# First expert stage of a vision tower: the shared expert's matmuls of two tiles spread over three iterations

**Profile.** One profiled execution on the slowest core, in us unless ns is written; L12 is line 12 of the kernel. 1 busy time (PEld: TensorE's weight loads), 2 busy tenths in 40 slices (PEclk: granted clock), 3 DMA queues, 4 the chain that ended last, 5 costly groups with the idle time before them and its releaser, 6 DMA issues. The chain is left out here.

```text
span 1567.9 us, 28803 instructions
## 1 busy us (share of the span) xinstructions
PE 1396.3 (89%) x9933; PEld 1107.4 (71%) x9957; DVE 848.0 (54%) x2168; ACT 678.5 (43%) x1508; POOL 546.7 (35%) x525
## 2 busy tenths in 40 slices
PE   0899889999999999999999856788998989999998
PEld 0899467888888888888888645566676655555675
DVE  7899536555555555555555424255445445454454
ACT  4566336554555555555544312234433424444100
POOL 3888411111111111101110016476567522222575
PEclk9999999999999999999999966898988999999999
DMA  8000599000000000000000015710110133333364
GB/s 224 1 1 2 180 385 347 0 0 0 0 0 0 0 0 0 0 0 0 0 0 1 1 56 107 155 44 31 38 44 28 44 108 107 104 104 102 119 214 149
DMA packets 71692, 105.75 MB, mean 67 GB/s; under 512 B 7824, under 2 KB 56144, under 8 KB 71360
## 3 DMA queue, kind: packets, MB, share of 16 engines
q1 hardware_dynamic: 57872, 69.80, 13.4%
q0 software_dynamic: 13744, 34.94, 8.2%
HBM read 48.79 MB, written 64.59 MB: 72 GB/s over the span
## 5 line engine op out<-in xcount | busy, mean ns | idle before, releaser
L978 ACT ACTIVATE prob<-scores,neg_max 128x257 f32<-128x257 f32 x256 | 119.5, 472 | 215.9 <-DVE neg_max L1075 215.4
L814 PE MATMUL bank<-qkv_input_hi,qk_weights_hi 128*128 128x256 f32 x512 | 160.7, 314 | 1.5 <-DVE qkv_input_lo L1133 1.5
L494 POOL TENSOR_TENSOR ln_pair<-ln_square 128x512 f32<-128x512 f32 (+1 forms) x33 | 42.7, 1293 | 331.5 <-ACT ln_square L516 331.3
L457 PE MATMUL s4d_acc<-mix,prod_re 128*128 128x128 f32 (+1 forms) x512 | 101.5, 281 | 52.5 <-DVE mix L421 44.6
L814 PE MATMUL bank<-qkv_input_hi,qk_weights_lo 128*128 128x256 f32 x512 | 145.4, 284 | 0.0
L814 PE MATMUL bank<-qkv_input_lo,qk_weights_hi 128*128 128x256 f32 x512 | 145.1, 283 | 0.0
L814 PEld LDWEIGHTS bank<-qkv_input_hi,qk_weights_hi 128*128 128x128 f32 x512 | 97.6, 191 | 32.0 <-issue 31.2
L564 POOL TENSOR_TENSOR ln_out<-ln_centred,ln_inv 128x1024 f32<-128x1024 f32 x16 | 37.9, 2372 | 232.2 <-PE bank L833 209.8
L457 PEld LDWEIGHTS s4d_acc<-mix,prod_re 128*128 128x128 f32 x512 | 79.4, 196 | 54.4 <-issue 44.6
L459 PE MATMUL s4d_acc<-mix,prod_im 128*128 128x128 f32 (+1 forms) x512 | 100.7, 279 | 0.0
L1075 DVE TENSOR_REDUCE neg_max<-scores 128x2 f32<-128x514 f32 x128 | 88.1, 689 | 22.5 <-PE scores L732 21.2
(11 more groups left out here) (309 smaller groups left out, 3733.5 us busy)
## 6 DMA issues: line engine op xcount, KB each, us to landing
expert_rows_by_region<-zeros SPq DMA_DIRECT2D x34, 1024.0 KB, 10.6
expert_rows<-expert_rows_by_region SPq DMA_DIRECT2D x72, 128.0 KB, 2.1
expert_out_by_tile<-expert_out POOLq DMA_DIRECT2D x72, 128.0 KB, 2.1
out<-store SPq DMA_DIRECT2D x32, 256.0 KB, 2.6
coef<-in_x SPq DMA_DIRECT2D x4, 1024.0 KB, 15.0
gate<-in_gate POOLq DMA_DIRECT2D x4, 704.0 KB, 10.7
up<-in_up POOLq DMA_DIRECT2D x4, 704.0 KB, 22.6
kept_normed<-normed_ring SPq DMA_DIRECT2D x5, 512.0 KB, 2.6
```

The source lines that it names most:

```text
L457: nc.tensor.matmul(out, prod_re[:, half, k].rearrange("p a b -> p (a b)"), moving, start=True, stop=False)
L494: nc.gpsimd.tensor_tensor(self.pair[:, :, 0:w], src[:, 0:2], src[:, 2:4], ALU.add).then_inc(self.pair_done, 1)
L814: ins = nc.tensor.matmul(proj[:, query, :], ws[:, which, k, cols], xs[:, k, :], start=(k == 0 and n == 0), stop=(k == KC - 1 and n == 2))
L978: nc.scalar.activation(prob[:, u % 2, hh, :], scores[:, u % 2, hh, 0:KEYS], ACT.Exp, bias=neg_max[:, u, hh:hh + 1], accum_out=denom[:, u, ...
```

**Timings so far.**

| what | value |
|---|---|
| time, median of 3 runs | 1576.56 us (1576.52 to 1579.55) |
| time of the profiled execution | 1569.82 us |
| its span | 1567.9 us |
| PE busy over the span | 1396.3 us (89%) |
| DVE busy over the span | 848.0 us (54%) |
| ACT busy over the span | 678.5 us (43%) |
| POOL busy over the span | 546.7 us (35%) |
| stretch 1033.27 to 1089.23 us (three iterations): PE, POOL busy | 48.53, 37.74 of 55.96 us |
| the same stretch: mean granted clock of TensorE | 0.94 |

**Task.**

```python
flat = layernorm(h).reshape(-1, 512)
g = flat @ shared_gate.T                       # 512 -> 352
u = flat @ shared_up.T
shared_out = sigmoid(g) * u @ shared_down.T    # 352 -> 512
weights = softmax(flat @ router_w.T)           # 8 experts
top_w, top_idx = top_k(weights, 2)
...                                            # the two chosen experts, in bfloat16
return h_plus_norm + shared_out + routed
```

**Change tried.** Iterations with t % 3 == 0 ("whole") now do items 1 and 2 and the projection of tile t; its item 0 is done at the end of the iteration before. Iterations with t % 3 == 1 ("split over two") do items 0, 1 and 2 of tile t, item 2 at their end, and the projection of that tile moves into the next iteration, which routes only. That iteration so has the projection of tile t - 1, ahead of the variance matmul, and item 0 of tile t + 1 at its end. Sigmoids, products and copies follow on ACT and DVE. The wait for the shared weights moves from the beginning of iteration 0 to the end of iteration -1. The matmuls themselves are the same.

```diff
@@ -1274,6 +1274,12 @@
     xs, ys, kept = scratch["rows"], scratch["routed"], scratch["normed"]
 
     BASE = HC * len(EARLY)
+
+    def whole(t):
+        return t in EARLY and t % 3 == 0
+
+    def split_over_two(t):
+        return t in EARLY and t % 3 == 1
 
     def width(t):
         return SEQS if t == SEQS else CHANNELS
@@ -1623,18 +1629,19 @@
                 ln.pe_mean(pe, 0)
                 ln.pe_variance(pe, 0)
                 for t in range(-1, TILES - 1):
-                    here, coming = t in EARLY, t + 2 < TILES
-                    if t == 0:
-                        pe.wait_ge(shared_in, 16 * 3)
-                    if here:
+                    coming = t + 2 < TILES
+                    if split_over_two(t):
                         gate_up(t, 0)
                     route(t + 1)
                     if coming:
                         ln.pe_mean(pe, t + 2, width(t + 2))
                     turn_rows(t + 1, 0, min(P, width(t + 1)))
-                    if here:
+                    if t in EARLY:
                         gate_up(t, 1)
+                    if whole(t):
                         gate_up(t, 2)
+                    if split_over_two(t - 1):
+                        project_down(t - 1)
                     if coming:
                         ln.pe_variance(pe, t + 2, width(t + 2))
                     places(t + 1)
@@ -1644,8 +1651,14 @@
                         pe.wait_ge(picked_done, TILES)
                         nc.tensor.matmul(rt[:, 0:EXPERTS], ones_b[:], running[:], start=True,
                                          stop=True).then_inc(counted, 1)
-                    if here:
+                    if whole(t):
                         project_down(t)
+                    if split_over_two(t):
+                        gate_up(t, 2)
+                    if t < 0:
+                        pe.wait_ge(shared_in, 16 * 3)
+                    if whole(t + 1):
+                        gate_up(t + 1, 0)
 
                 pe.wait_ge(table_done, 2)
                 pe.wait_ge(returned_done, 1)
@@ -1752,19 +1765,28 @@
                 ln.act_square(act, 0)
                 ln.act_rsqrt(act, 0)
                 for t in range(-1, TILES - 1):
-                    here, coming = t in EARLY, t + 2 < TILES
+                    coming = t + 2 < TILES
                     router_exp(t + 1)
                     if coming:
                         ln.act_square(act, t + 2, width(t + 2))
-                    if here:
-                        for item in range(HC):
-                            sigmoid(t, item)
+                    if split_over_two(t):
+                        sigmoid(t, 0)
+                    if t in EARLY:
+                        sigmoid(t, 1)
+                    if whole(t):
+                        sigmoid(t, 2)
                     if coming:
                         ln.act_rsqrt(act, t + 2, width(t + 2))
+                    if split_over_two(t - 1):
+                        store_base(t - 1)
                     if width(t + 1) > P:
                         store_rows(t + 1)
-                    if here:
+                    if whole(t):
                         store_base(t)
+                    if split_over_two(t):
+                        sigmoid(t, 2)
+                    if whole(t + 1):
+                        sigmoid(t + 1, 0)
 
                 for step in range(ROUTED_TILES + 2):
                     i = step
@@ -1918,22 +1940,27 @@
                 ln.dve_inv(dve, 0)
                 dve.wait_ge(routing_ready, 6)
                 for t in range(-1, TILES - 1):
-                    here, coming = t in EARLY, t + 2 < TILES
+                    coming = t + 2 < TILES
                     centre_logits(t + 1)
                     if coming:
                         ln.dve_centre(dve, tokens(t + 2), t + 2, width(t + 2))
                     store_rows(t + 1)
                     choose(t + 1)
-                    if here:
+                    if split_over_two(t):
                         hidden(t, 0)
+                    if t in EARLY:
                         hidden(t, 1)
                     if coming:
                         ln.dve_take_variance(dve, t + 2, width(t + 2))
-                    if here:
+                    if whole(t):
                         hidden(t, 2)
                     pick_places(t + 1)
                     if coming:
                         ln.dve_inv(dve, t + 2, width(t + 2))
+                    if split_over_two(t):
+                        hidden(t, 2)
+                    if whole(t + 1):
+                        hidden(t + 1, 0)
                 list_tiles()
 
                 for step in range(ROUTED_TILES + 2):
```

**Predicted.** PE bounds the first two iterations before, the layernorm chain the route-only one and, after, the split one. Three periods fall from 171.2 to 163.5 us, less clock falls (gain about 2.9 with one each): 1572 us, range 1567 to 1578.5.

**Effect.** The kernel now needs 0.70% more time.

The changed kernel takes 1584.54 us (median of 12 runs, 1579.10 to 1587.67), the kernel before 1572.8 us (median of 12 runs, 1568.25 to 1579.99). The ratio is 1.0070, 95% interval 1.0052 to 1.0088: slower by 11 to 12 us. The span of the profiled execution is 1583.1 us.

What follows compares the result with a forecast made beforehand.

Steps and rivals of the forecast that it cites:

- the three steps of the sum: Shared-expert stage, one period: whole iteration 21.84 us, split 15.4, route-only 17.3; together 54.5 against 55.96 or 57.64 before.
- the clock's term: Router matmuls behind two short idle stretches per period: a fall of the clock costs about 1.7 us, reducing the gain.
- two in each: Strongest way to the other side: two clock falls per period on PE-bound work, about 1578.5 us; slower by over 0.2% 0.10.
- One fall per period: Clock falling once in each of three periods: the gain shrinks to about 2.9 us.
- 7.7: Largest gain in us over the three periods where the change can act: 171.2 before, 163.5 after.
- expected nothing there: Last period, with a tile of 16 tokens: its short chain can't hide the projection, so no gain was expected.

**Why the prediction was wrong.**

**The main cause.** The low clock costs more after the change, because every fall of it now lies on work of TensorE that bounds the stage, and most falls there are long. Before, each full period of three iterations had a long fall, nearly 7 us at half the clock, in its route-only iteration (the last of the stage's four periods, whose last tile has 16 tokens, isn't a full one). That iteration waited for the layernorm chain anyway, so the fall cost 0.5 us (16.07 us, against 15.58 at full clock). In three of the four periods a short fall of about 3.3 us lay in the whole tile's iteration and cost 1.7 us (23.53 us against 21.84). After the change each period has two falls, and of the six in the three full periods four are long and cost 3.1 us each.

Over these three periods the clock cost 4.8 us before: they took 171.25 us, and 166.41 us at full clock, when the idle stretches were filled with matmuls whose result nobody reads. After the change it cost about 15.4 us: they took 177.07 us, against three times the 53.9 us that a period took at full clock with filling. That is 10.5 us more for the clock, and 4.7 us less for the order of work. Filling the changed kernel's idle stretches shortened the stage by 16.5 us and the kernel from 1584.5 to 1570.4 us; filling those of the kernel before shortened its stage by 8.1 us and the kernel from 1572.3 to 1567.3 us. The difference, 8.4 us, is nearly all of the 9.26 us by which the stage grew.

**At full clock, the three steps of the sum were right.** The prediction had 21.84 us for the iteration of a whole tile, 15.4 for the split one, bound by the layernorm chain, and 17.3 for the route-only one with the projection ahead of its variance matmul. With both idle stretches filled they took 21.84, 15.02 and 17.04 us.

**The step that failed is the clock's term, in number and in size.** The prediction said that a fall of the clock costs about 1.7 us, added one in each period, and held two in each for unlikely: 173 us for three periods. Two came in every period, one behind each idle stretch of 2.4 to 2.6 us, and three periods took 177.07 us. The 1.7 us were the price of a short fall, taken from the difference of two periods of the kernel before, one of which had such a fall in its whole tile's iteration and the other none. The long fall was in both of these periods, so the difference didn't show it. On work that bounds the stage the falls cost 1.5 to 3.1 us in the whole tile's iteration (23.33 to 24.95 us against 21.84) and 1.6 to 3.1 us in the route-only one (18.60 to 20.14 against 17.04).

TensorE runs at either 2.4 or 1.2 GHz; a mean of 0.89 over the 60.06 us of one period is 13.2 us at the lower level, and half of that, 6.6 us, is lost if PE bounds all of it. Measured were 6.2. The Trainium skill says the same ("TensorE: Matmul & The Clock Gate", Terms): the penalty is the time at the lower clock times one less its ratio. By that rule, the trace agrees where PE bounds the work, and not in the kernel before, where 10.4 us at the lower clock (0.91 over 57.64 us) cost 2.2 us and not 5.2.

**One fall per period was too few.** The prediction saw that two idle stretches stay, and took one fall as likely. The kernel before already had two in three of its four periods: the clock fell in an idle stretch of 5.54 us and, in three of four whole tiles' iterations, once more behind one of 0.96 to 1.34 us. After the change it fell behind every stretch of 2.4 and 2.6 us. With filling, where 0.47 or 0.48 us was left ahead of the route-only iteration, it fell behind two of four in one kernel and three of four in another. The Trainium skill ("TensorE: Matmul & The Clock Gate", HAM oscillation) names idle gaps beyond a certain length, followed by work that starts at the low clock, as a pattern that comes back in every round of a loop. By that rule falls in a loop with long gaps are expected, and the trace agrees on the repetition; on gaps as short as these the measurement decides.

**Two smaller slips.** By the prediction's own terms one fall per period leaves a gain of 2.6 us (7.7 less three times 1.7), not 2.9, and two make 173.7 us, not 173. And it counted from 1576.56 us, the median of 3 runs, where 12 runs gave 1572.8 us for the kernel before: it forecast 4.6 us less than its base, and 11.7 us more were measured.

**The last period isn't neutral.** The prediction expected nothing there. The projection stands in a route-only iteration whose next tile has 16 tokens; the iteration grew from 11.51 to 15.43 us, the whole tile's before it by 1.4 us, as its fall is now a long one, and the split one gave back 3.0: 2.3 us more in all. The end of the stage, where the last projection began at the low clock, added 1.7 us (20.96 us at a clock of 0.92, against 19.28 at 1.00).

**What was ruled out.** ACT has 22 more table loads in the changed kernel, 11 for the sigmoids and 11 for the router's exponential. The timeline of ACT between a split and a route-only iteration of the changed kernel shows where they lie:

```profile
1132.26 1.28 ACT L1744 ACT_TABLE_LOAD   x1
1133.55 0.38 ACT L1744 ACTIVATE sig_shared<-gate_up 96x256 f32<-96x256 f32 x1
1133.95 1.28 ACT L1750 ACT_TABLE_LOAD   x1
1138.46 0.22 ACT L1750 ACTIVATE router_logits<-router_logits 128x16 f32<-128x16 f32 x1 [3.22 <-DVE router_logits L1833]
```

The table for the router's exponential is back at 1135.23 us, 3.2 us before ACT gets the logits. With PE's order put back and only the whole tile's early sigmoids and products left, and with them 12 of the 22 loads, the stage took 318.75 us, where it took 318.61 before the change. And all 22 are in the changed kernel with filling, whose periods took 53.9 us at full clock.

Each moved piece by itself was no better: with the projection alone moved the kernel took 1601.83 us (the split iteration 17.45 us, with 6.69 us of idle time in one stretch), and with item 2 alone moved, the projection following it at once, 1586.16 us, as the projection then waits for item 2's sigmoid and product and the iteration takes 20.87 us.

**What stays open.** Why one fall lasts 3.3 us and another nearly 7, or over 10 in one iteration of a variant (0.65 over 14.75 us), and whether a single fall comes, is not settled by these runs: with the same 0.47 or 0.48 us left idle some iterations had one and some had none. To put the last period's projection back alone wasn't tried. The iterations and falls are read from one trace of each kernel; the medians of the whole time say the same with less detail.

**What to carry to other kernels.**

When work is moved to fill an idle engine, ask what the new idle stretches stand next to: here the matmuls behind a stretch ran at half rate for 3.3 or nearly 7 us. That cost nothing in a route-only iteration which waited for other engines (14.75 us at a clock of 0.65, 14.76 at 0.77), and up to 3.1 us in one that TensorE bounds. To price the clock, read the granted clock of each iteration and count every fall with its length. The difference of two periods hides a fall that both have. Where a stretch of two or three microseconds can't be closed, a few matmuls whose result nobody reads are worth a try: five of them in each took 14 us off this kernel, and five to twelve in each stretch of the kernel before took off 5 us.

**What the runs showed of the hardware.**

- The granted clock fell after idle stretches of 2.4 to 2.6 us in every period, and the iteration behind one had it at 0.83 over 20.14 us, 6.8 us at the lower level; PE had been idle 2.62 us before it and no more than 0.76 us at a time in the iteration ahead.
- With five matmuls of 256 columns in each such stretch and 0.29 us of it left, the clock stayed full through all four whole tiles' iterations (21.84 or 21.85 us); with 0.47 or 0.48 us left it fell in two of four route-only iterations.
- A table load on ACT took 1.28 us. 22 more of them (ACT busy 705.6 us after 678.5) are in the changed kernel; five of those for the router's exponential, between 1034 and 1160 us, were done 2.0 to 3.2 us before the logits came, and 12 loads more by themselves left the stage at 318.75 us, from 318.61.
